# Another interleaving of the four engines' streams in a six-layer graph network kernel

## The chip, the cores and the metric

One core of one Trainium2 chip. The metric is the device time of one execution in microseconds; several runs are shown by their median. The engines are TensorE (PE in the profile; its weight loads are PEld), VectorE (DVE), ScalarE (ACT), GpSimd (POOL) and SyncE (SP), which only issues DMAs here. Each engine runs its own instruction list in order; they meet only at semaphores.

## The reference

64 graphs of 128 nodes with 384 features, and an adjacency matrix per graph. Six graph layers, in four blocks, each block of the form x = x + block(relu(layernorm(x))):

```python
# block 0, two layers ("a"): u = h h^T/sqrt(384); attn = softmax(u)*adj, renormalised
#   ctx = triu(attn,1) @ (h Wl + bl) + diag(attn)*(h Ws + bs) + tril(attn,-1) @ (h Wr + br); h = relu(LN(ctx)*g + b)
# block 1, two layers ("b"): u = h (h W_left)^T above and on the diagonal, h (h W_right)^T below
#   attn = exp(u/sqrt(384))*adj, normalised; ctx = attn @ (h W_lin + b_lin); h = relu(LN(ctx))
# block 2 ("c", layer 1): 12 heads, softmax(q k^T/sqrt(384) + 2*adj) v, then @ Wo.T + bo
# block 3 ("c", layer 2): 12 heads, softmax(q k^T/sqrt(32) + beta*adj, masked by adj > 0) v
```

## The kernel before

All 19 weight matrices stay in SBUF as two fp16 parts (`w_hi`, `w_lo`), and a product is three fp16 matmuls (high x high, high x low, low x high) into fp32 PSUM. Every graph passes through blocks a, b and c. The kernel is a software pipeline over graphs: while c works on graph g, b works on g+1 and a on g+2 and g+3.

The work of each engine is cut into small steps, grouped in streams named by a letter: on TensorE a, b and c are the attention work of the blocks, w, x and y their products with weights, d the transpose of the adjacency; on the other engines there are a, b, c too, the norms (n, i, j, m), masks, and p (what follows the turned probabilities). A stream is a Python generator that yields after each step. `woven(engine, ...)` lays the streams of an engine into one list by the string `ORDER[engine]`: one letter is one step, the string is gone through once per graph (a period), and `FIRST[engine]` says in which period and at which occurrence a stream begins. Steps of different engines are not tied to one another by the order, only by the semaphores that a step waits for and sets. `SPLITS` places the splitting of weights 3 to 18 into high and low parts among the steps of the first periods: (period, place in the string), on ScalarE (high) and on VectorE (low).

Steps that the text below speaks of, by stream and engine, k the layer within a block:

- TensorE, c: turn (L451, transposes the input node_c into bank c0), score (L459, 24 small fp32 matmuls), pT, pv, oT. y: v.1, v.2 (L491, L493), q and k (three steps of 9 matmuls each), wo.1, wo.2 (L503, L505). a: turn (L346), u (L351, 9 matmuls), attT (L360), ctx (L363). w: hl.1, hl.2 (L371, L373), hr, hs; each is 5 matmuls. b: turn, u (L408, 9 matmuls of 256 columns), attT (L411), ctx. x: ml, mr, lin.1, lin.2 (L440, L442).
- VectorE, a: htalo (L732), eps (L713), scaled (L775), node (L784, writes node_a or affine_a from the root rstd_a). p: x2+wo (L947, adds block 2's result), c.eps (L718), c.shift (L722). b: triu (L818), usum (L821). i: x1 (L792).
- ScalarE, m: c.tot, c.negm, c.sq (L528 to L534: sum, mean, squares of x2), c.scale (L523, writes node_c). c: htc (L618), q, k copies. b: expo (L602). x: linhi.
- GpSimd: roots r.a, r.c, r.ab (L992, a power of a 128x1 column) and triup (L1012, a 128x128 mask product).

A step waits as in this excerpt, and TensorE's hl.1 waits for the same semaphore as the low half of u:

```python
def weight_a(g):
    for l in range(2):
        ...
        pe.wait_ge(*hta_lo_ready.at(g, k))
        rows_first(a0, m, hta_hi)
        yield
```

Of the kernel before, what the change touches and what calls it, by code (L numbers as in the profile page):

```python
# [16 lines left out]


ORDER = {
    "pe": "xyyybyaybyayywcwwwbwcacwcacccxxccxxxcxxyyabxxawbcwbyyyyyyyydbwcwxwxxcxxacxxwcccacccbxc",  # L20
    "act": "cnbxcbaccawccwcppcpbpwnbpbqammmbxmibiciawcinccbjnjjwccpbccpppbwj",
    "dve": "nbacaccaccncczcapapazppzbpabapabaapabapbipbbxabcibibbbacbmjbcccccajcaccabjqapapppbapababaa"
           "cbbaxbcabpbabb",
    "pool": "babqnacamb",
}
FIRST = {
# [4 lines left out]
}  # L31

SPLITS = {
    "act": [(1, 48), (1, 62), (2, 1), (2, 6), (2, 9), (2, 10), (2, 13), (2, 27),
            (2, 27), (2, 38), (2, 43), (2, 51), (2, 51), (2, 61), (3, 1), (3, 3)],
    "dve": [(0, 68), (0, 77), (0, 86), (0, 93), (1, 0), (1, 10), (1, 19), (1, 28),
            (1, 37), (1, 45), (1, 57), (1, 68), (1, 68), (1, 81), (1, 82), (1, 92)],
}


# [1053 lines left out]
```

## Time and profile before

| | |
|---|---|
| median of 3 runs | 3081.89 us (3081.56 to 3083.28) |
| the profiled execution's own time | 3083.28 us, span 3081.5 us |
| granted clock, mean | 0.987 |
| PE / DVE / ACT / POOL busy | 2996.8 / 2635.0 / 2073.2 / 411.8 us |
| PE / DVE / ACT / POOL share of the span | 97% / 86% / 67% / 13% |

Read the span in three parts: a fill of some 120 us in which weights arrive and the first graphs go through, a long steady part in which one graph leaves per period, and a drain of some 100 us. In a row the first number is a start (us from the span's start) and the second a length. Matmuls overlap: the time that one costs is the distance from its start to the next one's start, not its length.

### The profile page before, as it was taken

How to read it: one execution, taken by the hardware profiler on the slowest of the kernel's cores; microseconds unless marked ns; L12 is line 12 of the kernel's file. 1: busy time of each engine (PE TensorE's matmuls, PEld its weight loads, DVE VectorE, ACT ScalarE, POOL GpSimd, SP SyncE). 2: the span in 40 equal slices, each digit the busy share in tenths (PEclk: the TensorE clock that was granted, in tenths of full speed). 3: DMA queues.
4: the chain of work that ended last, by engine and by line, in shares of the span. 5: the costliest groups of instructions: out<-in, count | busy, mean ns of one | idle time of the engine just before them, and what ended most of it. 6: DMA issues, size and time to landing. Idle time of an engine off the chain costs nothing.

```text
span 3081.5 us, 87682 instructions
## 1 busy us (share of the span) xinstructions
PE 2996.8 (97%) x34944; PEld 2345.4 (76%) x34944; DVE 2635.0 (86%) x7641; ACT 2073.2 (67%) x6037; POOL 411.8 (13%) x652
## 2 busy tenths in 40 slices
PE   4899999999999999999999999999999999999986
PEld 2677777777777777777777777777777777777774
DVE  4788888888888888888888888888888888888884
ACT  4567667667666666667667667667667667666664
POOL 1111111111111111111111111111111111111100
PEclk8999999999999999999999999999999999999996
DMA  5000000000000000000000000000000000000000
GB/s 177 9 10 11 14 10 11 14 10 11 14 10 11 14 10 11 14 11 11 14 10 11 14 10 11 14 10 11 14 10 11 14 10 11 14 10 11 10 7 6
DMA packets 37904, 47.82 MB, mean 16 GB/s; under 512 B 4542, under 2 KB 37498, under 8 KB 37498
## 3 DMA queue, kind: packets, MB, share of 16 engines
q1 hardware_dynamic: 31408, 33.31, 3.4%
q10 hardware_dynamic: 6090, 8.91, 0.9%
q8 instruction: 278, 4.55, 0.6%
q14 instruction: 128, 1.05, 0.1%
HBM read 29.59 MB, written 12.58 MB: 14 GB/s over the span
## 4 chain that ended last, share of the span: by engine, by line
PE 94%; issue 1%; DVE 1%; ACT 1%; POOL 0%; POOLq 0%; ACTq 0%
PE bank_a L284 28%; PE bank_c L284 22%; PE bank_b L284 19%; PE bank_c L328 7%; PE bank_b L315 4%; PE bank_c L459 4%; PE bank_b L322 2%; PE bank_c L474 1%; PE bank_b L328 1%; PE bank_a L328 1%; PE bank_c L475 1%; PE bank_c L476 1%; PE bank_a L360 1%; PE bank_b L411 1%; PE bank_b L391 0%
## 5 line engine op out<-in xcount | busy, mean ns | idle before, releaser
L638 ACT ACTIVATE prob<-score,neg_head_max 128x128 f32<-128x128 f32 x1536 | 495.2, 391 | 13.3 <-DVE neg_head_max L901 8.4
L284 PE MATMUL bank_c<-htc_hi,w_hi 128*128 128x128 f16 x2304 | 405.9, 219 | 0.0
L284 PE MATMUL bank_c<-htc_lo,w_hi 128*128 128x128 f16 x2304 | 405.8, 219 | 0.0
L284 PE MATMUL bank_c<-htc_hi,w_lo 128*128 128x128 f16 x2304 | 405.8, 219 | 0.0
L284 PE MATMUL bank_a<-w_hi,hta_hi 128*128 128x384 f16 x1152 | 379.7, 330 | 0.0
L284 PE MATMUL bank_a<-w_lo,hta_hi 128*128 128x384 f16 x1152 | 378.2, 329 | 0.0
L896 DVE SCALAR_TENSOR_TENSOR score<-bank_c,bias 128x384 f32<-128x384 f32 x512 | 282.1, 551 | 67.1 <-PE bank_c L459 67.0
L699 DVE SCALAR_TENSOR_TENSOR pt_lo<-bank_c,pt_hi 128x384 f16<-128x384 f32 x512 | 274.4, 549 | 35.4 <-ACT pt_hi L518 28.0
L992 POOL TENSOR_TENSOR rstd_a<-var_eps_a,minus_half 128x1 f32<-128x1 f32 x128 | 109.2, 853 | 1367.5 <-DVE var_eps_a L713 1367.5
L901 DVE TENSOR_REDUCE neg_head_max<-score 128x3 f32<-128x384 f32 x512 | 282.0, 551 | 6.9
L518 ACT ACTIVATE pt_hi<-bank_c 128x384 f16<-128x384 f32 x512 | 231.8, 478 | 61.3 <-PE bank_c L328 61.3
L328 PE MATMUL bank_c<-ident,prob 128*128 128x128 f32 x1536 | 247.5, 277 | 14.6 <-ACT prob L638 14.4
L284 PE MATMUL bank_a<-w_hi,hta_lo 128*128 128x384 f16 x1152 | 252.0, 328 | 0.0
L284 PEld LDWEIGHTS bank_c<-htc_lo,w_hi 128*128 128x128 f16 x2304 | 225.7, 98 | 13.9 <-issue 0.2
L284 PEld LDWEIGHTS bank_c<-htc_hi,w_hi 128*128 128x128 f16 x2304 | 226.0, 98 | 12.5 <-issue 0.2
L328 PEld LDWEIGHTS bank_c<-ident,prob 128*128 128x128 f32 x1536 | 189.3, 143 | 55.4 <-ACT prob L638 20.1
L284 PEld LDWEIGHTS bank_c<-htc_hi,w_lo 128*128 128x128 f16 x2304 | 225.6, 98 | 0.0
L518 ACT ACTIVATE sides<-bank_a 128x384 f32<-128x384 f32 x256 | 124.3, 486 | 137.1 <-PE bank_a L284 137.1
L284 PE MATMUL bank_b<-htb_hi,w_hi 128*128 128x128 f16 x1152 | 206.1, 219 | 0.0
L284 PE MATMUL bank_b<-htb_lo,w_hi 128*128 128x128 f16 x1152 | 206.1, 219 | 0.0
L284 PE MATMUL bank_b<-htb_hi,w_lo 128*128 128x128 f16 x1152 | 206.1, 219 | 0.0
L284 PE MATMUL bank_a<-sides,attn_ta 128*128 128x384 f32 x512 | 197.9, 509 | 1.8 <-DVE attn_ta L753 1.6
(200 smaller groups left out, 9341.6 us busy)
## 6 DMA issues: line engine op xcount, KB each, us to landing
x_in<-x SPq DMA_DIRECT2D x64, 192.0 KB, 2.4
out<-y_out SPq DMA_DIRECT2D x64, 192.0 KB, 1.8
w_stage<-w_t ACTq DMA_DIRECT2D x8, 576.0 KB, 3.9
adj_in<-adj SPq DMA_DIRECT2D x64, 64.0 KB, 2.1
score<-w_t ACTq DMA_DIRECT2D x4, 576.0 KB, 3.9
prob<-w_t ACTq DMA_DIRECT2D x3, 576.0 KB, 4.2
norms<-norm_rows SPq DMA_DIRECT2D x8, 192.0 KB, 6.2
w_stage<-w_t SPq DMA_DIRECT2D x2, 576.0 KB, 6.1
```

The source lines that it names most:

```text
L284: mm = nc.tensor.matmul(out_ap, a, b, start=first and i == 0, stop=last and i == len(pairs_of) - 1)
L315: nc.tensor.matmul(bank[:, cols], w[:, m, c, cols], th[:, c, :], start=(o, c, n) == (0, 0, 0), stop=False, skip_group_check=True)
L322: mm = nc.tensor.matmul(bank[:, cols], w_hi[:, m, c, cols], tl[:, c, :], start=False, stop=(o, c) == (CHUNKS - 1, CHUNKS - 1), skip_group_ ...
L328: mm = nc.tensor.transpose(bank[:, c * 128:(c + 1) * 128], src(c), ident[:, :])
L360: nc.tensor.transpose(a1[:, 0:128], attn_a[:, :], ident[:, :]).then_inc(ata_done[g], 1)
L459: mm = nc.tensor.matmul(c_banks[j][:, c * 128:(c + 1) * 128], qk[rows, c, 0, :], qk[rows, c, 1, :], start=True, stop=True)
L518: return nc.scalar.activation(dst, src, ACT.Copy, scale=scale)
L638: ex = nc.scalar.activation(prob[:, j, c, :], score[:, j, c, :], ACT.Exp, bias=neg_head_max[:, j, c:c + 1])
L699: return V.scalar_tensor_tensor(dst, src, scale, hi, op0=ALU.mult, op1=ALU.subtract)
L896: V.scalar_tensor_tensor(score[:, j, :, :], chunked(c_banks[j][:, 0:D]), scale, bias[:, :].unsqueeze(1).to_broadcast([128, CHUNKS, 128]), ...
L901: V.tensor_reduce(neg_head_max[:, j, :], score[:, j, :, :], AX.X, ALU.max, negate=True)\
L992: P.tensor_tensor(rstd[of][:, :], src, exponent[:, :], ALU.pow).then_inc(root_ready[of][g], 1)
```

## The change

The strings of `ORDER` are replaced, `FIRST` and `SPLITS` with them. No step is added or removed, and no instruction, wait or semaphore within a step changes. In every string most letters keep their neighbours; some steps move by one to eight places.

```diff
--- before.py
+++ after.py
@@ -17,24 +17,24 @@
 
 
 ORDER = {
-    "pe": "xyyybyaybyayywcwwwbwcacwcacccxxccxxxcxxyyabxxawbcwbyyyyyyyydbwcwxwxxcxxacxxwcccacccbxc",
-    "act": "cnbxcbaccawccwcppcpbpwnbpbqammmbxmibiciawcinccbjnjjwccpbccpppbwj",
-    "dve": "nbacaccaccncczcapapazppzbpabapabaapabapbipbbxabcibibbbacbmjbcccccajcaccabjqapapppbapababaa"
-           "cbbaxbcabpbabb",
-    "pool": "babqnacamb",
+    "pe": "yyybacbwwwwcwacwcbacxxcccxcxxxcxayybxxwwcabyybyyyyyydbwcwxxxxaxwcxcacxccwcccxbcxyyyyya",
+    "act": "ccxaqcbacwcwncppcpbpbwpbammmxbmcwibiiacniccbnjjjwcbcpccpppbwjncb",
+    "dve": "abcabccbcbcabccbcaapzppbpzazpabapabapaaaapbbpibxbcabibbiabbabcjbamcccjcccajaccbappppbapaaa"
+           "abncbbanqcpbax",
+    "pool": "qacmabbnab",
 }
 FIRST = {
-    "pe": {"a": (0, 4), "b": (1, 6), "c": (2, 20), "d": (1, 0), "w": (0, 6), "x": (1, 10), "y": (3, 0)},
-    "act": {"a": (1, 2), "b": (2, 7), "c": (4, 0), "i": (2, 0), "j": (3, 0), "m": (4, 0), "n": (0, 2), "p": (4, 0), "q": (3, 0), "w": (1, 3), "x": (3, 0)},
-    "dve": {"a": (0, 12), "b": (1, 14), "c": (2, 18), "i": (1, 0), "j": (2, 0), "m": (1, 0), "n": (0, 0), "p": (3, 0), "q": (2, 0), "x": (1, 1), "z": (3, 0)},
-    "pool": {"a": (1, 0), "b": (2, 1), "c": (3, 0), "m": (1, 0), "n": (0, 0), "q": (2, 0)},
+    "pe": {"a": (0, 3), "b": (1, 6), "c": (2, 20), "d": (1, 0), "w": (0, 6), "x": (1, 9), "y": (2, 13)},
+    "act": {"a": (1, 2), "b": (2, 6), "c": (3, 15), "i": (2, 0), "j": (3, 0), "m": (4, 0), "n": (0, 1), "p": (4, 0), "q": (4, 0), "w": (1, 3), "x": (3, 0)},
+    "dve": {"a": (1, 13), "b": (2, 19), "c": (3, 18), "i": (2, 0), "j": (3, 0), "m": (2, 0), "n": (0, 0), "p": (4, 0), "q": (3, 0), "x": (2, 1), "z": (4, 0)},
+    "pool": {"a": (1, 2), "b": (2, 2), "c": (4, 0), "m": (2, 0), "n": (0, 0), "q": (3, 0)},
 }
 
 SPLITS = {
-    "act": [(1, 48), (1, 62), (2, 1), (2, 6), (2, 9), (2, 10), (2, 13), (2, 27),
-            (2, 27), (2, 38), (2, 43), (2, 51), (2, 51), (2, 61), (3, 1), (3, 3)],
-    "dve": [(0, 68), (0, 77), (0, 86), (0, 93), (1, 0), (1, 10), (1, 19), (1, 28),
-            (1, 37), (1, 45), (1, 57), (1, 68), (1, 68), (1, 81), (1, 82), (1, 92)],
+    "act": [(1, 39), (1, 48), (1, 48), (1, 61), (1, 61), (2, 3), (2, 7), (2, 9),
+            (2, 21), (2, 24), (2, 24), (2, 24), (2, 37), (2, 43), (2, 48), (2, 50)],
+    "dve": [(1, 59), (1, 64), (1, 79), (1, 87), (1, 92), (1, 97), (2, 0), (2, 17),
+            (2, 29), (2, 33), (2, 40), (2, 45), (2, 52), (2, 59), (2, 65), (2, 79)],
 }
```

Written out for one period in the steady part, from wo.2 of graph g on (a step of another graph carries its number):

```
PE before:   wo.2 | a.turn1(g+3) | b.u2(g+1) | lin.1 lin.2 (g+1) | a.u1(g+3) | hl.1(g+3) | b.attT2(g+1) | c.turn2 | hl.2(g+3) | b.ctx2(g+1) | v.1
PE after:    wo.2 | b.u2(g+1) | lin.1 lin.2 (g+1) | hl.1 hl.2 (g+3) | c.turn2 | a.u1(g+3) | b.attT2(g+1) | v.1      (a.turn1 before wo.1)
DVE before:  eps2(g+2) scaled2(g+2) | x2+wo | node2(g+2) | triu2(g+1) | htalo1(g+3) | c.eps | usum2(g+1) | x1(g+2) | c.shift
DVE after:   x2+wo | eps2 scaled2 node2 (g+2) | htalo1(g+3) | c.eps | triu2 usum2 (g+1) | c.shift | x1(g+2)
POOL before: r.a2(g+2) | r.c | r.ab(g+2) | triup(g+2)
POOL after:  r.a2(g+2) | r.c | triup(g+2) | r.ab(g+2)
ACT before:  c.tot c.negm c.sq | b.expo2 linhi2 (g+1) | c.scale | ab.tot(g+2) | b.atThi2(g+1) | ab.negm(g+2) | htc2
ACT after:   c.tot c.negm c.sq | linhi2 b.expo2 (g+1) | c.scale | htc2
```

And on TensorE between the last k step of layer 1 and the score step, both of graph g:

```
PE before:   k.3 | hl.1(g+2) layer 2 | score1
PE after:    k.3 | b.attT1(g+1) | a.u2(g+2) | score1 | b.ctx1(g+1) | hl.1(g+2) layer 2
```

In the fill, u of block a comes after hl instead of before it, in graphs 0 and 1 too, and 11 instead of 9 of the weights 3 to 18 are split on VectorE before x1 of graph 0; all 16 are split before c of graph 0 begins in both.

## Rows read from the trace of the kernel before

**Rows 1.** Busy time per stretch: us and instructions per engine, clock, DMA share, GB/s.
```profile
0.00:50.00 50.00, 19.56 (x89) 10.52 (x90) 19.70 (x44) 19.72 (x33) 10.23 (x15) 0.90 0.59 182
...
1000.00:1462.80 462.80, 462.80 (x5462) 364.47 (x5461) 406.92 (x1191) 319.56 (x942) 63.07 (x100) 1.00 0.04 12
```

**Rows 2.** Chain that ended last, two neighbouring graphs: start, length, what.
```profile
1027.09 4.64 PE bank_c L284 x64
...
1073.37 4.64 PE bank_c L284 x64
```

**Rows 3.** Timeline of TensorE (PE), 1529 to 1535 us: start, length, instruction.
```profile
1529.15 0.33 PE L284 MATMUL bank_c<-w_hi,htc_hi 128*128 128x384 f16 x1
...
1529.96 0.49 PE L328 MATMUL bank_a<-ident,node_a 128*128 128x128 f32 x3
1530.29 0.27 PE L284 MATMUL bank_b<-m_hi,htb_hi 128*128 128x256 f16 x1
...
1531.27 0.33 PE L284 MATMUL bank_b<-bias_hl,ones 128*128 128x384 f16 x1
...
1532.89 0.33 PE L284 MATMUL bank_a<-hta_hi 128*128 128x128 f16 x3
...
1533.40 0.33 PE L284 MATMUL bank_a<-bias_hl,ones 128*128 128x384 f16 x1
...
1534.25 0.33 PE L411 MATMUL bank_b<-ident,attn_b 128*128 128x128 f32 x1
1534.41 0.49 PE L328 MATMUL bank_c<-ident,node_c 128*128 128x128 f32 x3
```

**Rows 4.** Timeline of VectorE (DVE), 1529 to 1534 us.
```profile
1529.53 0.14 DVE L713 TENSOR_SCALAR var_eps_a<-mean_var_a 128x1 f32<-128x1 f32 x1
...
1530.16 0.56 DVE L947 SCALAR_TENSOR_TENSOR x<-bank_c,x 128x384 f32<-128x384 f32 x1
1530.64 0.62 DVE L784 SCALAR_TENSOR_TENSOR affine_a<-scaled_a,rstd_a,norms 128x384 f32<-128x384 f32 x1
...
1532.49 0.15 DVE L718 TENSOR_SCALAR var_eps_c<-squares_c 128x1 f32<-128x1 f32 x1
...
1532.76 0.56 DVE L792 SCALAR_TENSOR_TENSOR x<-affine_a,x_in 128x384 f32<-128x384 f32 x1
1533.30 0.16 DVE L722 TENSOR_TENSOR shift_c<-neg_mean_c,rstd_c 128x1 f32<-128x1 f32 x1
```

**Rows 5.** Timeline of GpSimd (POOL), 1500 to 1550 us; in brackets its idle time before.
```profile
1529.76 0.85 POOL L992 TENSOR_TENSOR rstd_a<-var_eps_a,minus_half 128x1 f32<-128x1 f32 x1 [13.40 <-DVE var_eps_a L713]
1532.72 0.55 POOL L992 TENSOR_TENSOR rstd_c<-var_eps_c,minus_half 128x1 f32<-128x1 f32 x1 [2.11 <-DVE var_eps_c L718]
...
1536.81 0.46 POOL L1012 TENSOR_TENSOR tri_mask<-adj_in,upper_incl 128x128 f32<-128x128 f32 x1
```

**Rows 6.** Timeline of VectorE beside the last of those rows.
```profile
1536.87 0.40 DVE L722 TENSOR_TENSOR shift_ab<-neg_mean_ab,rstd_ab 128x1 f32<-128x1 f32 x1
```

**Rows 7.** Timeline of ScalarE (ACT), the scaling of the last norm.
```profile
1533.56 0.71 ACT L523 ACTIVATE node_c<-x,shift_c,rstd_c 128x384 f32<-128x384 f32 x1
```

**Rows 8.** The same, where TensorE waits next for a copy of ScalarE.
```profile
1554.42 0.49 ACT L618 ACTIVATE htc_hi<-bank_c 128x384 f16<-128x384 f32 x1 [2.42 <-PE bank_c L328]
...
1515.03 0.49 ACT L518 ACTIVATE qk<-bank_c 128x384 f32<-128x384 f32 x1 [2.01 <-PE bank_c L284]
```

**Rows 9.** Timeline of TensorE at those two places.
```profile
1555.03 0.33 PE L284 MATMUL bank_c<-bias_hl,ones 128*128 128x384 f16 x1
...
1514.77 0.22 PE L284 MATMUL bank_c<-htc_hi,w_lo 128*128 128x128 f16 x1
...
1515.73 0.95 PE L459 MATMUL bank_c<-qk 32*128 32x128 f32 x24
```

**Rows 10.** Groups of instructions of the first 100 us: busy, mean ns; idle before.
```profile
L668 ACT ACTIVATE w_hi<-w_stage 128x1152 f16<-128x1152 f32 x10 | 11.6, 1158 | 10.6 <-DMA w_stage<-w_t 5.8 <-DVE w_lo L699 4.6 <-issue 0.3
...
L699 DVE SCALAR_TENSOR_TENSOR w_lo<-w_stage,w_hi 128x1152 f16<-128x1152 f32 x10 | 13.6, 1358 | 16.5 <-ACT w_hi L668 16.4
```

## The prediction

> **What bounds the kernel now.** I read three views, in this order. First the busy times by stretch [rows 1]: between 1000 and 1462.8 us TensorE is busy in 462.80 of 462.80 us at clock 1.00, VectorE in 406.92 (88%), ScalarE in 319.56 (69%). So in the steady part TensorE is the bound and no other engine's speed matters, only whether its results come in time. In the first 50 us TensorE is busy in 19.56 us: the fill is bound by the latency of one graph's chain, and the drain by the last one's. Second the chain that ended last [rows 2]: the same piece comes back after 46.28 us, the period of a graph. Some 60 such periods, from 141 to 2925 us, make 2777 of the 3081.5 us. Third the timelines of one period, to see how much TensorE loses although it counts as busy, and how early each input is there.
>
> A step's cost on TensorE is start to start. wo.2, five 384-column matmuls like each step of hl, lin and v, cost 1529.96 - 1529.15 = 0.81, a triple transpose 0.33, b.u 0.98, two lin 1.62, nine 128-column matmuls (a.u; q, k and mr too) 0.51 [rows 3]. But hl.1 cost 0.85 (1533.40 to 1534.25), and b.attT2, a single transpose, 0.16 where another one costs 0.12: behind both TensorE waited 0.04 to 0.05 for an input that came just then. There are five such places in a period; the other three read 0.07, 0.07 and 0.08. Together 0.32 us of the 46.28. That is all that another order can win in the steady part: 0.32 x 60 = 19 us.
>
> **The change part by part.** No instruction is added or removed, so each engine's work per period is the same. What can change is waiting, on TensorE alone. I laid each new string out by the steps' costs and looked, for each step of TensorE, whether the chain that feeds it fits into the time that the new string leaves.
>
> *(1) wo.2 to c.turn2.* After the change these lie between the two starts: wo.2 0.81, b.u2 0.98, two lin 1.62, two hl 1.62, sum 5.03 us. Before it was 1534.41 - 1529.15 = 5.26 [rows 3]. The chain that has to fit: x2+wo starts 1530.16 - 1529.15 = 1.01 after wo.2 [rows 3, 4], and the next VectorE step 0.48 later (1530.64). Before, eps2 and scaled2 had already run, so node2's root was computed while VectorE waited for wo.2. Now eps2 comes behind x2+wo, and node2 has to wait for it: eps to the root's start 0.23, root 0.85, 0.03 to start, 1.11 in all [rows 4, 5]. So node2 starts at 1.01 + 0.48 + 1.11 = 2.60. Behind it are queued htalo1 at 3.13 (0.53 as between x1 and c.shift [rows 4]) and c.eps at 3.61 (0.48). Before, c.eps started 1532.49 - 1530.16 = 2.33 after x2+wo behind ScalarE's squares [rows 4], which would be 3.34 here; so node2 makes it at least 0.27 late. From c.eps to c.shift it takes 0.81 (1532.49 to 1533.30, the root r.c of 0.55 between), so c.shift starts at 4.42; triu2 and usum2 lie between and fit.
>
> c.shift itself took 0.16 [rows 4]. But now GpSimd does triup right behind r.c, as it did behind r.ab before, and there the same operation beside it, shift_ab, took 0.40 and ended with tri_mask (1536.81 + 0.46 = 1537.27 [rows 5, 6]). I take 0.40: both are a 128x1 product whose operands lie in SBUF, started within 0.1 us of triup. The Trainium skill (SBUF — State Buffer, Who interferes with whom) has VectorE operations with two SBUF inputs and GpSimd operations exclude each other for a whole instruction. The rows agree for tri_mask, but not for a root: x1 ran 0.56 from 1532.76 while r.c ran from 1532.72 [rows 4, 5], undelayed. By the rule usum2 would wait for r.c as well, and c.scale would come some 0.07 later, 4 us over the run. The sum does without it.
>
> c.shift ends at 4.82, c.scale starts 0.10 to 0.03 behind it, say 4.85, and c.turn2 starts 0.85 after c.scale's start (1533.56 to 1534.41 [rows 3, 7]): 5.70. TensorE arrives at 5.03 and waits 0.67, of which I count 0.66. On the way hl.1 waits too: htalo1 ends at 3.13 + 0.56 = 3.69, hl.1 is due at 3.41. That wait lies inside the 0.66 and is not added. Bounds: with c.shift at 0.16 it is 0.43; if the root took 0.55, as r.c does, 0.3 less again, 0.12.
>
> *(2) c.turn2 to v.1.* Before 1.63 us. Now turn 0.33, a.u1 0.51, b.attT2 0.12 to 0.16: 0.96 to 1.00. Needed: the turned rows reach ScalarE after 0.53, htc takes 0.49, and v.1 started 0.12 after its end (1554.42 + 0.49 to 1555.03 [rows 8, 9]): 1.14. TensorE waits 0.14 to 0.18; I take 0.15.
>
> *(3) k.3 to score1.* Before, score1 starts 0.96 after k.3's last matmul (1514.77 to 1515.73 [rows 9]): 0.06 for that matmul, 0.81 for hl.1, and 0.09 that stand in front of score whatever its inputs. Now b.attT1 (0.12 to 0.16) and a.u2 (0.51) stand in hl.1's place: 0.78 to 0.82, that is 0.14 to 0.18 less. The copy of k starts at 1515.03, ends at 1515.52, and score started at 1515.73 [rows 8, 9], 0.21 behind it; with 0.18 less it would be 0.03 behind, and 0.12 is the least that I found between a ScalarE result and the TensorE step that waits for it [rows 8, 9]. So it waits 0.08 to 0.18; I take 0.15.
>
> *(4) The rest.* The five places with 0.32 us change: at each the feeding step now has more room, or lies inside a longer wait. I count all 0.32 as won. Against it, lin.1 of layer 1, which moves ahead of b.u1, comes 0.05 before its input, and at oT, wo.1, b.ctx, a.ctx2 and b.u2 the room is 0.1 or less by my layout: 0 to 0.2 together, taken as 0.05 for lin.1 alone. Waits of other engines cost nothing while TensorE has work. The DMAs of x and adj are issued by SP behind x1 and the masks; they keep over 1 us of room, and TensorE waits for none.
>
> Sum per period: 0.66 + 0.15 + 0.15 + 0.05 - 0.32 = +0.69 us. Over 60 periods +41 us.
>
> *(5) Fill and drain.* Two more weights are split before x1 of graph 0, each 1.16 on ScalarE and then 1.36 on VectorE in a row [rows 10], up to 5.0 us; hl before u1 puts another 1.6 (full clock) to 3.2 us into the chain of graph 0. Afterwards those two weights no longer delay block b, -5.0. The drain keeps its order for the last graph. I take +1, bounds -6 and +8.
>
> The sum is made against the profiled execution: 3083.28 + 41 + 1 = 3125. It was 1.4 us above the median, so the predicted time is 3124 us.
>
> **The rivals.**
> - *(A) The small waits go and no new one comes.* If each engine runs ahead enough for the new order, 19 us are won: 3063. For it speaks that VectorE is idle 12% of the time. Against it: the chain in (1) starts at TensorE's own wo.2 and ends at TensorE's c.turn2, so running ahead can't shorten it. It decides only if node2 doesn't sit before c.eps, or the chain fits in 5.03.
> - *(B) No visible change.* The new waits and the 0.32 cancel, e.g. at (1) of 0.12 with (2) and (3) near 0.1: 3076 to 3088.
> - *(C) Only half of it.* triup doesn't meet c.shift, or the root of node2 takes 0.55: (1) is 0.12 to 0.42, the sum +0.15 to +0.45: 3092 to 3110.
> - *(D) The tight places of (4) all wait* 0.2 more, and the fill gives +8: 3124 + 12 + 7 = 3143 and up.
>
> **How the numbers follow.** My forecast (3110 to 3138) 0.50, C 0.20, D 0.14, B 0.06, A 0.08, and 0.02 for a much longer steady wait. Within 0.2%, about 6 us, is what a measurement of this kernel can't tell from no change. The range 3094 to 3147 takes in C's upper part, my forecast and most of D, with some 0.18 left out. Slower 0.86, same 0.06, faster 0.08.
>
> **What would show it.** In the profile after, the period should be 46.9 to 47.0 us. c.turn2 (transposes of node_c, every second one) should start 5.7 us after wo.2, with shift_c at 0.40 beside tri_mask; node2 (affine_a) should start 2.6 after wo.2; the L284 matmul on bank_a behind lin.2 should wait for hta_lo; v.1 of layer 2 should start 1.14 after the turn; score1 0.9 to 0.95 after k.3's last matmul. I am wrong if c.eps starts right behind the squares, if the period is under 46.3, or if the first score of graph 0 shifts by more than 8 us.

## The result, and the profile after

The change takes 3138.6 us (median of 4 runs, 3137.4 to 3139.8) where the kernel before took 3082.6 in the same session (4 runs, 3081.6 to 3083.8): a ratio of 1.0181, with a 95% interval of 1.0164 to 1.0199. It is 56 us slower. The forecast was 42 us slower, 3124 us, with a range up to 3147.

The loss is read first from the starts of score1 (the 24 score matmuls of layer 1), since it stands once in every graph. In the kernel before they start at 126.75 (graph 0) and 2904.23 us (graph 60). The timeline of TensorE after the change has for graphs 0, 30, 31 and 60:

```profile
136.24 0.95 PE L459 MATMUL bank_c<-qk 32*128 32x128 f32 x24
...
1544.50 0.95 PE L459 MATMUL bank_c<-qk 32*128 32x128 f32 x24
1591.44 0.95 PE L459 MATMUL bank_c<-qk 32*128 32x128 f32 x24
...
2953.53 0.95 PE L459 MATMUL bank_c<-qk 32*128 32x128 f32 x24
```

So graph 0 is 9.5 us late; the 60 periods take 2817.3 instead of 2777.5 us, 39.8 more; and from graph 60's score1 to the end of the span it is 184.3 instead of 177.3, 7.0 more. Together 56.3, the difference of the two spans (3137.8 and 3081.5). A steady period is 46.94 us instead of 46.28.

Busy time by stretch, columns as in [rows 1]. After:

```profile
0.00:50.00 50.00, 14.26 (x60) 7.35 (x61) 18.82 (x37) 18.30 (x29) 9.88 (x15) 0.82 0.59 185
...
60.00:80.00 20.00, 8.34 (x37) 4.34 (x38) 12.48 (x25) 10.45 (x20) 1.82 (x3) 0.66 0.47 146
...
1000.00:1469.40 469.40, 467.39 (x5461) 362.91 (x5460) 402.23 (x1191) 323.17 (x941) 57.56 (x101) 1.00 0.04 12
```

Ten periods now take 469.4 us, and in them TensorE shows 2 us of open idle time; before it showed none. The middle row is in the fill: 8.3 us of work in 20, where the kernel before did 14.95 in the same 20 us.

The place that the prediction costed highest, wo.2 to c.turn2, on TensorE (answers to [rows 3]). wo.2 starts at 1559.37, b.u2 runs from 1560.28, two lin from 1561.26, hl.1 and hl.2 from 1563.12, c.turn2 at 1565.05:

```profile
1559.37 0.33 PE L284 MATMUL bank_c<-w_hi,htc_hi 128*128 128x384 f16 x1
...
1560.28 0.27 PE L284 MATMUL bank_b<-m_hi,htb_hi 128*128 128x256 f16 x1
...
1561.26 0.33 PE L284 MATMUL bank_b<-bias_hl,ones 128*128 128x384 f16 x1
...
1563.12 0.34 PE L284 MATMUL bank_a<-bias_hl,ones 128*128 128x384 f16 x1
...
1565.05 0.55 PE L328 MATMUL bank_c<-ident,node_c 128*128 128x128 f32 x3
...
1566.17 0.34 PE L284 MATMUL bank_c<-bias_hl,ones 128*128 128x384 f16 x1
```

The same microseconds on VectorE (answers to [rows 4]), GpSimd [rows 5] and ScalarE [rows 7]:

```profile
1560.38 0.56 DVE L947 SCALAR_TENSOR_TENSOR x<-bank_c,x 128x384 f32<-128x384 f32 x1 [0.15 <-PE bank_c L284]
1560.85 0.14 DVE L713 TENSOR_SCALAR var_eps_a<-mean_var_a 128x1 f32<-128x1 f32 x1
1560.91 0.61 DVE L775 SCALAR_TENSOR_TENSOR scaled_a<-ctx_a,mean_var_a,norms 128x384 f32<-128x384 f32 x1
1561.98 0.62 DVE L784 SCALAR_TENSOR_TENSOR affine_a<-scaled_a,rstd_a,norms 128x384 f32<-128x384 f32 x1 [0.45 <-POOL rstd_a L992]
1562.51 0.55 DVE L702 SCALAR_TENSOR_TENSOR hta_lo<-bank_a,hta_hi 128x384 f16<-128x384 f32 x1
1562.98 0.14 DVE L718 TENSOR_SCALAR var_eps_c<-squares_c 128x1 f32<-128x1 f32 x1
...
1563.79 0.41 DVE L722 TENSOR_TENSOR shift_c<-neg_mean_c,rstd_c 128x1 f32<-128x1 f32 x1
```

```profile
1561.08 0.86 POOL L992 TENSOR_TENSOR rstd_a<-var_eps_a,minus_half 128x1 f32<-128x1 f32 x1 [11.97 <-DVE var_eps_a L713]
1563.20 0.55 POOL L992 TENSOR_TENSOR rstd_c<-var_eps_c,minus_half 128x1 f32<-128x1 f32 x1 [1.26 <-DVE var_eps_c L718]
1563.72 0.46 POOL L1012 TENSOR_TENSOR tri_mask<-adj_in,upper_incl 128x128 f32<-128x128 f32 x1
```

```profile
1564.29 0.71 ACT L523 ACTIVATE node_c<-x,shift_c,rstd_c 128x384 f32<-128x384 f32 x1 [0.16 <-DVE shift_c L722]
```

Read down from wo.2's start: x2+wo 1.01 behind it, node2 2.61, the end of htalo1 3.69 (hl.1 starts at 3.75), c.eps 3.61, c.shift 4.42 and 0.41 long beside tri_mask, c.scale 4.92, c.turn2 5.68. The prediction had 1.01, 2.60, 3.69, 3.61, 4.42 and 0.40, 4.85, 5.70.

### The profile page after: what moved, and what is told of

The parts are those of the page before. It is cut to its first block and busy times, and to the rows that moved or that the text cites. A ratio compares the mean times of both kernels' runs of the same rounds, so it can differ in the third digit from the quotient of the medians.

```text
span 3137.8 us, 87682 instructions
## 1 busy us (share of the span) xinstructions
PE 3032.1 (97%) x34944; PEld 2337.5 (74%) x34944; DVE 2606.3 (83%) x7641; ACT 2094.4 (67%) x6037; POOL 377.2 (12%) x652
## 5 line engine op out<-in xcount | busy, mean ns | idle before, releaser
L284 PE MATMUL bank_c<-htc_hi,w_hi 128*128 128x128 f16 x2304 | 397.2, 220 | 0.0
L284 PE MATMUL bank_c<-htc_lo,w_hi 128*128 128x128 f16 x2304 | 397.1, 219 | 0.0
L284 PE MATMUL bank_c<-htc_hi,w_lo 128*128 128x128 f16 x2304 | 397.0, 219 | 0.0
L328 PE MATMUL bank_c<-ident,prob 128*128 128x128 f32 x1536 | 257.8, 278 | 14.1 <-ACT prob L638 13.7
L518 ACT ACTIVATE m_hi<-bank_b 128x384 f16<-128x384 f32 x256 | 125.1, 489 | 142.3 <-PE bank_b L322 126.7
L284 PE MATMUL bank_a<-sides,attn_ta 128*128 128x384 f32 x512 | 188.1, 490 | 2.8 <-DVE attn_ta L753 2.6
L284 PE MATMUL bank_c<-w_lo,htc_hi 128*128 128x384 f16 x576 | 190.0, 331 | 0.0
```

The source lines that it names most:

```text
L284: mm = nc.tensor.matmul(out_ap, a, b, start=first and i == 0, stop=last and i == len(pairs_of) - 1)
L328: mm = nc.tensor.transpose(bank[:, c * 128:(c + 1) * 128], src(c), ident[:, :])
L518: return nc.scalar.activation(dst, src, ACT.Copy, scale=scale)
```

## The experiments

Twelve kernels were run. "Loss" is the median over that of the kernel before in the same session; the period and the start of graph 0's score1 are from each one's trace.

| kernel | loss us | period us | score1 of graph 0 |
|---|---|---|---|
| before | 0 | 46.28 | 126.8 |
| after the change | +56.0 | 46.94 | 136.2 |
| root_first | +62.4 | 47.04 | 135.1 |
| mask_last | +39.3 | 46.70 | 134.3 |
| both_moves | +45.5 | 46.80 | 134.6 |
| diag_early | +35.3 | 46.62 | 134.0 |
| root_alone | +66.1 | 47.31 | 127.4 |
| mask_alone | +16.9 | 46.53 | 126.8 |
| fill_of_before | +40.4 | 46.94 | 125.3 |
| steps_of_before | +40.2 | 46.94 | 124.3 |
| fewer_splits_first | +46.4 | 46.94 | 130.1 |
| u_first_in_fill | +56.8 | 46.94 | 135.1 |
| small_waits | -13.6 | 46.07 | 127.1 |
| small_waits_late_splits | -15.1 | 46.07 | 124.9 |

**mask_last**: tri_mask behind r.ab again, on the changed kernel.

```
-    "pool": "qacmabbnab",
+    "pool": "qacambbnab",
```

> The changed kernel with GpSimd's tri_mask product moved from behind r.c to behind r.ab, where it was before the change. Theory (c.shift takes 0.40 instead of 0.16 because tri_mask runs beside it): c.shift reads 0.16 again, shift_ab 0.40, c.turn2 starts 5.44 instead of 5.68 us after wo.2, the period is 46.70 us and the time 3138.6 - 14 = 3124 us. Rival (the extra 0.24 of c.shift isn't on the path, because c.scale waits for something else): no change, 3138.6 us. Second rival: shift_ab, longer now, makes a.turn1 late, and what is won at c.turn2 is lost there.

3121.5 us (ratio 1.0126, 1.0112 to 1.0140), period 46.70: the theory to 0.01 us a period. The time is 2.5 us under the theory's 3124; in the trace score1 of graph 0 comes 1.9 us earlier and the drain is 2.7 us shorter than in the changed kernel. VectorE's timeline has c.shift back at its own length:

```profile
1554.83 0.16 DVE L722 TENSOR_TENSOR shift_c<-neg_mean_c,rstd_c 128x1 f32<-128x1 f32 x1
```

**root_first**: x2+wo behind eps2 and scaled2, on the changed kernel.

```
 around x2+wo in the VectorE string (p is x2+wo, then eps2, scaled2)
-    ...azpabapabapaaaap...   aggr2, x2+wo, eps2, scaled2, node2
+    ...azpabapabaaapaap...   aggr2, eps2, scaled2, x2+wo, node2
```

> The changed kernel with one step moved: on VectorE x2+wo comes behind eps2 and scaled2 of the next graph instead of ahead of them, so that node2's root is computed while VectorE waits for wo.2, as before the change. Theory (eps2 and the root of 0.85 us behind x2+wo are what makes c.eps late): node2 starts 1.5 instead of 2.6 us after wo.2, c.eps falls back to the end of ScalarE's squares, 3.34 us behind wo.2, c.shift stays at 0.40; c.turn2 starts 5.43 us after wo.2 instead of 5.68, so the period is 46.94 - 0.25 = 46.69 us and the time 3138.6 - 15 = 3124 us. Rival (c.eps is already set by the squares and the wait of c.turn2 comes from c.shift alone): period 46.94 and 3138.6 us, no change.

3144.6 us (1.0203, 1.0189 to 1.0217), period 47.04: slower by 0.10 a period. Both theories missed. VectorE's timeline says why (wo.2 started at 1561.34 by the same count as above):

```profile
1562.03 0.17 DVE L708 BATCH_NORM_AGGREGATE mean_var_a<-stats_a 128x2 f32<-128x6 f32 x1
1562.23 0.15 DVE L713 TENSOR_SCALAR var_eps_a<-mean_var_a 128x1 f32<-128x1 f32 x1
1562.30 0.61 DVE L775 SCALAR_TENSOR_TENSOR scaled_a<-ctx_a,mean_var_a,norms 128x384 f32<-128x384 f32 x1
1562.83 0.55 DVE L947 SCALAR_TENSOR_TENSOR x<-bank_c,x 128x384 f32<-128x384 f32 x1
1563.37 0.62 DVE L784 SCALAR_TENSOR_TENSOR affine_a<-scaled_a,rstd_a,norms 128x384 f32<-128x384 f32 x1
1563.90 0.55 DVE L702 SCALAR_TENSOR_TENSOR hta_lo<-bank_a,hta_hi 128x384 f16<-128x384 f32 x1
1565.04 0.15 DVE L718 TENSOR_SCALAR var_eps_c<-squares_c 128x1 f32<-128x1 f32 x1 [0.58 <-ACT spent_c L534]
```

hta_lo is early now and hl.1 no longer waits. But aggr2 (L708, the mean and variance that eps2 reads) comes only 0.69 behind wo.2's start, as in the changed kernel, so eps2 and scaled2 push x2+wo 0.48 back. ScalarE's three passes over x follow it, and c.eps now waits 0.58 for the squares, not for the queue. In the kernel before, the two steps had run while VectorE waited for wo.2; moving x2+wo alone doesn't bring that back, the steps that feed aggr2 would have to come earlier too.

**both_moves** has both edits.

> Both edits together: x2+wo behind scaled2 and tri_mask behind r.ab. If the two terms of the wait at c.turn2 add, as the chain that was laid out has it, c.turn2 starts 5.19 us after wo.2 (due at 5.03), the period is 46.94 - 0.49 = 46.45 us and the time 3138.6 - 29 = 3109 us. Rival (the two hide behind each other, so that one of them alone brings nothing or both bring no more than one): 3124 us.

3127.7 us (1.0146, 1.0132 to 1.0159), period 46.80 = 46.94 - 0.24 + 0.10. The two places add, each with its own measured size.

**diag_early**: mask_last, and VectorE's order there as `rden2 diag2 ztest hout1 mllo2 ctx2 bns2 otlo mrlo2 aggr2 eps2 scaled2 x2+wo`. Here diag2 feeds ScalarE's self_part of layer 2 (self2), which ctx2 needs; bns2 are ctx2's statistics, which aggr2 gathers; hout1 is the input of oT.

```
-    ...azpabapabapaa...
+    ...aazpbaapbaaap...
```

> The changed kernel with tri_mask behind r.ab (3121.5 us, period 46.70) and VectorE's steps around x2+wo reordered: diag2 right behind rden2, bns2 ahead of otlo, then mrlo2, aggr2, eps2, scaled2 and only then x2+wo. Putting x2+wo behind scaled2 alone cost 0.10 us a period, as aggr2 came too late by then. Theory (with diag2 and so ScalarE's self2, ctx2 and bns2 0.3 us earlier, x2+wo is only 0.1 us late and node2 0.9 us earlier): hl.1 no longer waits 0.22 us for htalo1, c.turn2 waits 0.1 us for the norm, period 46.55 us, time 3113 us. Rival (hout1 comes later behind diag2, and oT waits what hl.1 no longer does): 46.70 us and 3121 us.

3117.1 us (1.0113, 1.0098 to 1.0129), period 46.62: half of the gain. hl.1 and b.u2 stopped waiting (0.22 and 0.12 won), but c.turn2 waits 0.09 more than in mask_last, and oT 0.18 more (0.32 instead of 0.14) for hout1, which comes behind diag2 now: the rival's mechanism at part of its size. This is also the run in which x2+wo behind scaled2 does what it was meant to. c.eps waits for ScalarE's squares and starts 3.35 behind wo.2 (at 1548.27), where the kernel before had 3.34 and mask_last 3.62; c.turn2 follows at 5.18 instead of 5.44:

```profile
1551.62 0.15 DVE L718 TENSOR_SCALAR var_eps_c<-squares_c 128x1 f32<-128x1 f32 x1 [0.59 <-ACT spent_c L534]
```

**root_alone** and **mask_alone** put one part of the change each into the kernel before.

```
 VectorE string of the kernel before (root_alone)
-    ...abapabaapab...   mrlo2, eps2, scaled2, x2+wo, node2
+    ...abapabpaaab...   mrlo2, x2+wo, eps2, scaled2, node2
 GpSimd string of the kernel before (mask_alone)
-    "pool": "babqnacamb",
+    "pool": "babqnacmab",
```

> The kernel before with one part of the change alone: on VectorE x2+wo moves ahead of eps2 and scaled2 of the next graph. Theory (this place makes the largest term of the loss): eps2 starts 1.49 us behind wo.2's start, node2 at 2.60, triu2 and htalo1 follow, c.eps starts at 4.0 instead of 3.34, and c.turn2 about 0.6 us later than the 5.26 after wo.2 that it had; period 46.28 + 0.6 = 46.9 us, time 3082.5 + 36 = 3119 us. Rival (TensorE has the room, since the order of its steps is still the old one): 3082.5 us.

> The kernel before with the other part alone: GpSimd's tri_mask product right behind r.c. Theory: c.shift takes 0.40 instead of 0.16 us; c.turn2, which waited 0.05 us for c.scale, starts 0.15 to 0.24 us later, period 46.43 to 46.52 us, time 3091 to 3097 us. Rival (shift_ab gets back from 0.40 to 0.16, and turn1 of block b gains as much as c.turn2 loses): 3082.5 us.

mask_alone took 3098.7 us (1.0055, 1.0040 to 1.0070), just above the 3091 to 3097 expected, its period 46.53, +0.25: the whole 0.24 of the longer shift, and the rival's exchange with shift_ab didn't come. root_alone took 3147.9 us (1.0212, 1.0194 to 1.0229), period 47.31: right in kind (c.eps started 3.94 behind wo.2, 4.0 was expected) and much larger than the 3119 expected. The rest is one GpSimd instruction, read beside VectorE:

```profile
1564.84 1.00 POOL L992 TENSOR_TENSOR rstd_c<-var_eps_c,minus_half 128x1 f32<-128x1 f32 x1 [1.59 <-DVE var_eps_c L718]
```

```profile
1564.68 0.28 DVE L821 TENSOR_TENSOR u_sum<-tri_u 128x128 f32<-128x128 f32 x1
1564.88 0.55 DVE L792 SCALAR_TENSOR_TENSOR x<-affine_a,x_in 128x384 f32<-128x384 f32 x1
1565.87 0.16 DVE L722 TENSOR_TENSOR shift_c<-neg_mean_c,rstd_c 128x1 f32<-128x1 f32 x1 [0.44 <-POOL rstd_c L992]
```

r.c took 1.00 us where it takes 0.55 in [rows 5], 0.45 of the 1.03 us that this kernel loses in a period.

**fill_of_before** and **steps_of_before**: the changed kernel, but what starts in the first 200 us comes in the order of the kernel before; in the second the weight splits stay where the change put them.

```
+            for letter in PREFIX[engine]:      # 238 steps of TensorE, 313 of VectorE, ...
+                next(steps[letter])
             while live:
                 ...
                     if (period, seen[letter]) >= first[letter] and letter in live:
-                        if next(streams[letter], "ended") == "ended":
-                            live.discard(letter)
+                        step(letter)           # skips as many of a letter as PREFIX had
```

> The changed kernel, but every engine takes its first steps (238 of TensorE, 197 of ScalarE, 313 of VectorE, 34 of GpSimd, all weight splits among them: what starts in the first 200 us of the kernel before) in the order of the kernel before, and the remaining ones in the changed order. Theory (9.8 us of the loss are made in the fill, by the order of its steps and the place of the splits): score1 of graph 0 starts at 126.8 us again instead of 136.5, the period stays 46.94, and the time is 3138.6 - 9.8 = 3129 us. Rival (the 9.8 us are the distance that the changed steady order needs between its blocks, and come back when the kernel changes over): score1 of graph 0 at 126.8, but by graph 6 the starts are those of the changed kernel again, and the time stays 3138.6 us.

> The changed kernel; in the first 200 us every engine takes its steps in the order of the kernel before, but the 16 weight splits stay where the change put them, each behind the same step as in the changed kernel. Together with the run that had the steps and the splits of before it parts the fill's loss. Theory (hl ahead of u1 and the splits have about equal shares): score1 of graph 0 at 130 to 132 us, time 3126 to 3128 us (the run with both had 125.3 and 3122.6). First rival (all from the steps): 125.3 and 3122.6 us. Second rival (all from the splits): 136 and 3134 us or more.

3122.6 us (1.0133, 1.0119 to 1.0147) and 3123.5 us (1.0132, 1.0118 to 1.0146). The fill's loss isn't the steady order's: with 46.94 us periods from graph 2 on, the advance stays to the end. Of the 17.3 us between the spans of the changed kernel and fill_of_before, 10.9 are at score1 of graph 0, 2.3 in the two periods behind it, and 4.1 in the drain, where both take the same steps in the same order; the theory had 9.8 in all. And with the old order of the steps the changed splits cost nothing at score1: it comes at 124.3, no later than with the old splits. Some of its 12 us advance over the changed kernel is clock, though: between 80 and 100 us TensorE had 1.00 there and 0.83 in the changed kernel, whose row is the second:

```profile
80.00:100.00 20.00, 17.85 (x148) 12.24 (x147) 14.02 (x44) 7.44 (x19) 3.71 (x5) 1.00 0.00 1
```

```profile
80.00:100.00 20.00, 16.10 (x118) 10.01 (x116) 12.70 (x37) 6.22 (x14) 2.45 (x4) 0.83 0.00 1
```

**fewer_splits_first**: only the splits moved, on the changed kernel (ScalarE's list likewise).

```
     "dve": [
-            (1, 59), (1, 64), (1, 79), (1, 87), (1, 92), (1, 97), (2, 0), (2, 17), ...
+            (1, 64), (1, 79), (1, 92), (1, 97), (2, 17), (2, 29), (2, 33), (2, 40), ...
```

> The changed kernel with only the places of the weight splits altered: VectorE does 8 instead of 11 of them ahead of x1 of graph 0 (one instead of two ahead of attT of layer 1), the three others come in graph 0's block b. Theory (each split ahead of x1 lies on the chain of graph 0, and block b has room for them): x1 of graph 0 starts 3 to 4 us earlier (67.1 to 63 or 64 us), score1 of graph 0 at 132 to 134 instead of 136.5 us, period 46.94, time 3134 to 3136 us. Rival (what is won ahead of x1 is given back in block b, since its weights come later; this is what the prediction took for the other direction): x1 earlier, score1 of graph 0 at 136.5 us, time 3138.6 us.

3129.7 us (1.0153, 1.0139 to 1.0167). x1 of graph 0 starts at 56.8 instead of 67.1, much more than expected, of which 6.1 us are left at score1. So with the changed order of steps the splits do matter. But 3.4 us of the loss at score1 stay, with 8 weights split ahead of x1 where the kernel before has 9, so the order costs something without them too. Its four times lie 6 us apart (3127.5 to 3133.5), and the trace is that of the slowest.

**u_first_in_fill**: TensorE's first 24 steps alone, u1 ahead of hl.

```
-    first steps "awwawwawawaawwwwwawaawwa"
+    first steps "aawwwwawwaaawwwwwawaaaww"
```

> The changed kernel, TensorE alone altered and only in its first 24 steps: u1 of block a ahead of hl in graphs 0 and 1, hs.2 of graph 0 ahead of ctx1, as in the kernel before. Theory (hl ahead of u1 puts its 3.1 us into graph 0's chain): rowmax1 of graph 0 starts at 22.6 instead of 25.7 us, turn2 of block a 2 to 3 us earlier than 44.8, score1 of graph 0 at 134 instead of 136.5 us, time 3136 us. Rival (the chain stands behind VectorE's and ScalarE's splits anyway, which themselves wait for each other): turn2 of block a and score1 of graph 0 less than 0.5 us earlier, 3138.5 us.

3138.6 us (1.0183, 1.0168 to 1.0198). rowmax1 of graph 0 at 22.6 and turn2 2.0 us earlier, as in the theory; score1 only 1.2 us earlier, and nothing to be measured in the time: between the theory and the rival, which had less than 0.5 us at both places. On VectorE of the changed kernel one sees what stood behind it:

```profile
31.24 1.36 DVE L699 SCALAR_TENSOR_TENSOR w_lo<-w_stage,w_hi 128x1152 f16<-128x1152 f32 x1 [1.58 <-ACT w_hi L668]
32.52 0.42 DVE L753 TENSOR_TENSOR attn_ta<-bank_a,upper_lower 128x256 f32<-128x256 f32 x1
...
34.25 1.36 DVE L699 SCALAR_TENSOR_TENSOR w_lo<-w_stage,w_hi 128x1152 f16<-128x1152 f32 x1 [0.98 <-ACT w_hi L668]
38.26 0.62 DVE L766 SCALAR_TENSOR_TENSOR ctx_a<-bank_a,r_den_a,self_part 128x384 f32<-128x384 f32 x1 [2.65 <-ACT self_part L586]
```

attT1's copy had its input at 29.6 and stood behind a split until 32.5, ctx1 and then hs.2 on TensorE behind it, and self_part behind those: block a of graph 0 is a row of such handovers.

**small_waits** and **small_waits_late_splits**: the kernel before with two of its five small waits taken out, the second with some splits later as well.

```
-    "pe": "xyyybyaybyayywcwwwbwcacwcaccc...",
+    "pe": "xyyybyaybyayywcwwwbwccawcaccc...",
-    "dve": "nbacaccaccncczcapapazppzb...",
+    "dve": "nbacaccaccncczacpapazppzb...",
```

> The kernel before with two swaps of neighbours: on TensorE attT2 of block a comes behind pT1.1 instead of ahead of it (its input, hr2's copy, came 0.07 us late), on VectorE attT2's copy comes ahead of the fourth head maximum (ctx2 waited 0.075 us for it). Theory (two of the five small waits go, the engines have room for the rest): period 46.28 - 0.145 = 46.14 us, time 3082.2 - 8.7 = 3074 us. Rival (the fourth exp, 0.4 us later, makes pT1.3 or pv1.3 late by more than is won): period 46.28 or longer, 3082 us or more.

> The same two swaps, and of the weight splits of VectorE those of the fourth to the ninth later weight behind later steps than in the kernel before (behind rowmax2, den2, diag2, bns2 and block a's first steps of graph 1 instead of node1, eps, shift and so on), ScalarE's accordingly, the last ones unmoved. Theory (htalo2 of graph 0 waited 2.4 us behind such a split): turn1 of block b of graph 0 starts 2 to 4 us earlier than 66.7 us, score1 of graph 0 2 to 4 us earlier than 126.8, and the time is 3074 - 3 = 3071 us. Rival (the loads of the later weights hang on these splits, so that block b waits for its weights instead): score1 of graph 0 at 126.8 us or later, 3074 us or more.

3069.7 us (0.9956, 0.9944 to 0.9969) and 3068.3 us (0.9951, 0.9938 to 0.9965). Both beat both kernels. The period fell by 0.217, not by 0.145; where the other 0.07 comes from is told at the end. The later splits brought graph 0's score1 from 127.1 to 124.9 and the median 1.4 us down, which lies within the intervals.

## Why the prediction was right, and which term was not

**The period: +0.69 forecast, +0.66 measured.** By its terms, in us of a period:

| term | forecast | measured | read from |
|---|---|---|---|
| (1) wo.2 to c.turn2 | +0.66 | +0.65 | 1565.05 - 1559.37 = 5.68, due 5.03 |
| (2) c.turn2 to v.1 | +0.15 | +0.18 | 1566.17 - 1565.05 = 1.12 |
| (3) in front of score1 | +0.15 | +0.08 | 0.17 now, 0.09 before |
| (4) lin.1 | +0.05 | +0.08 | |
| (4) oT | 0 | +0.19 | waits 0.14 for hout1, and costs 0.05 more |
| (4) the five small waits | -0.32 | -0.32 | none of them is left |
| two smaller waits of before | 0 | -0.04 | |
| ctx1 and ctx2 | 0 | -0.18 | 1.29 each instead of 1.37 and 1.39 |
| v.1 and b.ctx1 | 0 | +0.02 | each costs 0.01 more |
| sum | +0.69 | +0.66 | |

(1) came out link by link, the root of 0.86, the shift of 0.41 and the wait of hl.1 inside it. Its causes were argued from [rows 4] to [rows 6]. They are now shown for the shift: without tri_mask beside it the period is 0.24 shorter on the changed kernel, and with it 0.25 longer on the kernel before. For x2+wo ahead of scaled2, root_alone shows that this place alone costs 1.03 us a period in the old order, 0.45 of it through a root of another length; in the changed order diag_early, which undoes it and brings aggr2 forward, takes another 0.26 off the way to c.turn2. Together these are 0.50 of the 0.65. Two links were off in opposite directions: c.scale came 0.07 later than laid out, and TensorE followed its start by 0.76 instead of the 0.85 of [rows 3, 7]. The 0.07 isn't the one that the prediction worked out for usum2 waiting for r.c: usum2 ran its usual 0.29 and c.shift was on time.

(2) was right. (3) was half as large as taken, the lower end of its 0.08 to 0.18: the copy of k and score stood 0.10 apart, less than the 0.12 that was taken for the least, and score1 started 0.85 after k.3's last matmul, not 0.9 to 0.95. (4) called oT tight by 0.1 and counted it at nothing; it waits 0.14. That b.u2 waits 0.12 for m_lo lies inside (1). So the near exactness of the sum is partly luck: oT was missed by 0.19 one way and ctx by 0.18 the other.

**Fill and drain: +1 forecast, +16.5 measured.** This is the term of the sum that was mis-sized, and it makes the 14.6 us between forecast and result, of which the period took back about 1. Its bounds, -6 and +8, didn't hold it either, and one of the prediction's signs of being wrong came true, as the first score of graph 0 moved by 9.5 us and not by at most 8. That the time still lies in the range is owed to the room that was left for D, not to the account of the fill.

The fill has 9.5 of it. The prediction let two more splits delay x1 of graph 0 by 5.0 and hl by 1.6 to 3.2, and then gave 5.0 back in block b. The delay came, 7.0 us at x1 (60.05 to 67.07). It was never given back: turn1 of block b was 8.4 us late, that of block c 10.7. The giving back exists: in steps_of_before x1 came at 64.2, 4.1 later than in the kernel before, and score1 2.5 us earlier (the kernel before had clock 0.83 between 80 and 100 us too, so a part of this is clock). It needs the old order of steps: from turn1 of block b to turn1 of block c graph 0 took 52.0 us in the kernel before, 44.5 in steps_of_before, 54.3 in the changed kernel and 55.6 in fewer_splits_first. In the new order the splits' delay reached score1 (6.1 us of it came off by moving them). The share of hl ahead of u1 was named rightly in the chain, 2.0 us at turn2, and weighed 1.2 at score1. What in the new order of the steps keeps block b from catching up wasn't isolated and stays open.

A part of the 9.5 may be clock too: up to score1 of graph 0 the mean granted clock was 0.88 in the kernel before and 0.84 in the changed one, and mask_last, whose fill differs only in GpSimd's order, had 0.87 and its score1 1.9 us earlier.

The drain has 7.0 of it. "The drain keeps its order for the last graph" held in effect: from its score1 to the end it was 0.4 us more. But the graphs ahead of that run in the new order too: from score1 of graph 60 on, the next three starts of score1 lie 0.7, 2.6 and 3.3 us further apart than before. The granted clock is in it as well. In the rows of the ten microseconds that begin 15 us behind score1 of graph 61, first the changed kernel, then fill_of_before:

```profile
3015.47:3025.47 10.00, 8.19 (x41) 4.30 (x40) 6.18 (x20) 5.30 (x16) 2.38 (x4) 0.83 0.01 2
```

```profile
3002.24:3012.24 10.00, 8.19 (x71) 5.42 (x70) 7.59 (x25) 5.88 (x17) 2.93 (x5) 1.00 0.01 2
```

Same steps, 8.19 us of TensorE in both, yet 41 matmuls at clock 0.83 against 71 at 1.00: for part of the stretch TensorE ran at the lower of its two levels. c.turn2 of graph 61 starts 20.1 behind score1 in both, and q.1, which comes behind v.1 and v.2, follows it 4.94 later in the changed kernel and 3.25 later in fill_of_before. steps_of_before had 0.83 there as well. From score1 of graph 60 to the end it was 184.3 us in the changed kernel, 180.2 in fill_of_before, 181.5 in steps_of_before, 177.3 before. Since the changed kernel and fill_of_before take the same steps in the same order there, the 4.1 us between them aren't the order's; 1.7 of them are the stretch just read, and the clock fell differently elsewhere in the drain too. So some 3 to 4 us belong to the order by these runs, an estimate and not an isolated figure; which clock a kernel gets can't be told from them.

**The rivals.** A, B and C fell with the period: they needed the chain in (1) to fit or nearly so, and it took the 5.68 us laid out. D was the one that named the fill at +8 and the tight places; the tight places did wait (0.22 more than counted), but ctx took most of it back (0.18), and the 3138.6 us lie between the forecast's own range (to 3138) and D's 3143.

## What to carry over

Where the order of in-order queues is changed, lay out the longest chain between two steps of the bounding engine, with what is queued ahead of each link; that gave the steady loss to 5%, if partly by luck. Do the same for the fill, graph by graph, instead of a balance of what is moved: a delay at the start comes back later only if the engines' next steps have room for it, and here it didn't. When a step is to be moved back to hide a latency, check first that its own input is there: in root_first eps2 and scaled2 had nothing to hide behind, because aggr2 came after wo.2 had begun.

## What the runs showed of the hardware

VectorE and GpSimd can delay each other by a whole instruction, and the delayed one then takes its usual time. A root beside scaled_a ends at 1561.94, which is 0.55 behind 1561.39, 0.13 before scaled_a's end. c.shift beside tri_mask ends at 1564.20, 0.16 behind 1564.04, 0.14 before tri_mask's end. r.c of root_alone ends 0.55 behind 1565.29, 0.14 before x1's end. The Trainium skill (SBUF — State Buffer, Who interferes with whom) describes a pair of SBUF ports under an exclusive lock, for which VectorE instructions with two SBUF inputs contend with GpSimd instructions that read SBUF. These three cases agree with it. Two overlaps of the same kind passed without a delay: r.c (0.55) and x1 (0.56) in the kernel before, which the prediction held against the rule, and r.c (0.55) and usum2 (0.29, from 1563.49) in the changed kernel. The starts in the trace don't tell which it will be: x1 begins 35 ns behind r.c in the kernel before and 36 ns behind it in root_alone (means over some 20 graphs), with usum2 ending 0.12 behind r.c's start in both; in the one r.c takes 0.55 in every one of them, in the other 1.00. 0.45 us a period hang on it, and what decides it stays open.

A float32 product of four 384-column matmuls (ctx of block a) costs TensorE less right behind a transposition than behind a wait. The rows are ctx2 of the kernel before, which waited for its input, of the changed kernel, and of small_waits, where only the wait is gone:

```profile
1522.28 1.56 PE L284 MATMUL bank_a<-sides,attn_ta 128*128 128x384 f32 x4
```

```profile
1552.17 1.46 PE L284 MATMUL bank_a<-sides,attn_ta 128*128 128x384 f32 x4
```

```profile
1516.09 1.46 PE L284 MATMUL bank_a<-sides,attn_ta 128*128 128x384 f32 x4
```

From its start to the next step's it is 1.39, 1.29 and 1.29. Behind f16 products (ctx1 of the kernel before, of small_waits too) it is 1.37. So a small wait can cost double: 0.075 that ctx2 waited, and 0.10 for starting behind a wait. In small_waits the two waits gave 0.15 a period, ctx2's own cost another 0.10 and that of block a's attT2 0.03. Against it the last pv step of layer 1 waited 0.07 more, for the fourth exp that now comes later: the rival's mechanism, at part of its size. That adds up to 0.21 of the 0.217 that the period fell.
